# First attention: value products in 64x64 tiles, swapped query halves, another order of the masks

## The edit

Value products of full height are gone: every value product is a 64x64 tile, fed by one half of the rows. The pieces of the two units are interleaved so that one row half works on one unit's bank while the other row half works on the other's; then they are exchanged, each behind a wait for the other's last piece into that bank (`beats`, `ebbs`). Where all queries of a piece are needed, one matmul streams both query halves. In the scores the query halves of every second head swap column halves of the array in the first token tile (`y`), with a mask turned in the same way for VectorE (`turnedmask`). VectorE masks bank 2 ahead of bank 0; the next unit's scores start when banks 1 and 2 are masked, and wait for bank 0 at their fifth piece. The counts of several semaphores follow; those lines are left out below.

```diff
@@ attention_plan
-    a.isold, a.isnew = G.many(2, 128)
+    a.isold, a.isnew, a.turnedmask = G.many(3, 128)
...
@@ attention_pe, scores
-        past(e, s["masked"], 3 * i)
+        past(e, s["masked"], 3 * i - 1)
         for p, qt, j, last in ((0, 0, 0, 0), (1, 1, 0, 0), (0, 0, 1, 0), (1, 1, 1, 1), (0, 1, 0, 0), (1, 0, 0, 0),
                                (0, 1, 1, 1), (1, 0, 1, 1)):
...
             if (p, qt, j) == (1, 0, 0):
-                e.wait_ge(*s["early"](i + 1))
+                e.wait_ge(*s["early"](2 * i + 2))
+            if (p, qt, j) == (0, 1, 0):
+                past(e, s["masked"], 3 * i)
             k0 = 256 * (n % 2 ^ p)
             for x in range(2):
-                k1, k2 = (64 * x, 192 + 64 * x) if qt else (0, 64 + 64 * x)
-                m = e.matmul(o[64 * x:64 * x + 64, k1:k2], q[r, 256 * c + 128 * qt + 64 * x:256 * c + 128 * qt + 64 * x + 64],
+                y = x if qt else x ^ j
+                k1, k2 = (64 * y, 192 + 64 * y) if qt else (0, 64 + 64 * y)
+                m = e.matmul(o[64 * x:64 * x + 64, k1:k2], q[r, 256 * c + 128 * qt + 64 * y:256 * c + 128 * qt + 64 * y + 64],
                              kt[r, k0 + k1:k0 + k2], start=True, stop=True)
-                done(m, s["half"], last and x == 1)
-                done(m, s["early"], (p, qt, j, x) == (0, 0, 1, 1))
+                done(m, s["half"], last)
+                done(m, s["early"], (p, qt, j) == (0, 0, 1))
@@ attention_pe, values
-        def whole(u):
-            pt, bank = a.PT[u % 2], a.Ob[u % 2]
-            for part, tile, q in ((0, 0, 1), (1, 0, 0), (2, 1, 1)):
-                at = 256 if part else 0
-                for r in range(2):
-                    x = pt[:, 512 * part:512 * part + 512].rearrange("p (a r q) -> p r a q", a=2, r=2)[:, r, :, 64 * q:64 * q + 64]
-                    o = bank[64 * r:64 * r + 64, at:at + 256].rearrange("p (a q) -> p a q", a=2)[:, :, 64 * q:64 * q + 64]
-                    e.matmul(o, v[:, 128 * tile + g0:128 * tile + g0 + 64], x, start=False, stop=False)
-
-        def half(u, part, tile, rows, q, first, last, *ends):
-            pt, at = a.PT[u % 2], 256 if part else 0
+        def piece(u, part, rows, qs, *ends, first=False, last=False):
+            pt, at, tile = a.PT[u % 2], 256 if part else 0, part // 2
             for r in range(2):
-                x = pt[rows, 512 * part:512 * part + 512].rearrange("p (a r q) -> p r a q", a=2, r=2)[:, r, :, 64 * q:64 * q + 64]
-                o = a.Ob[u % 2][64 * r:64 * r + 64, at:at + 256].rearrange("p (a q) -> p a q", a=2)[:, :, 64 * q:64 * q + 64]
-                m = e.matmul(o, v[rows, 128 * tile + g0:128 * tile + g0 + 64], x, start=first, stop=last)
+                turned = r == 1 and part == 0
+                for q, w in [(q, 64) for q in qs] if turned or len(qs) == 1 else [(0, 128)]:
+                    p = 64 * (q ^ turned)
+                    x = pt[rows, 512 * part:512 * part + 512].rearrange("p (a r q) -> p r a q", a=2, r=2)[:, r, :, p:p + w]
+                    o = a.Ob[u % 2][64 * r:64 * r + 64, at:at + 256].rearrange("p (a q) -> p a q", a=2)[:, :, 64 * q:64 * q + w]
+                    m = e.matmul(o, v[rows, 128 * tile + g0:128 * tile + g0 + 64], x, start=first and q == qs[0], stop=last)
                 for end in ends:
-                    done(m, s[end], r == 1)
+                    done(m, s[end])
...
-        half(i, 0, 0, low, 0, True, False)
-        half(j, 1, 0, high, 1, True, False, "beats")
-        half(i, 2, 1, low, 0, False, False, "beats")
-        whole(i)
-        whole(j)
+        piece(i, 0, low, (0, 1), first=True)
+        piece(j, 1, high, (0, 1), first=True)
+        piece(i, 2, low, (0, 1))
+        piece(j, 0, high, (1,))
+        piece(j, 2, high, (1,), "beats")
+        piece(i, 1, low, (0,), "ebbs")
         e.wait_ge(*s["beats"](2 * n + 2))
-        half(j, 0, 0, low, 0, False, False)
-        half(i, 1, 0, high, 1, False, True, "values")
-        half(j, 2, 1, low, 0, False, True, "values")
+        piece(j, 2, low, (0, 1))
+        e.wait_ge(*s["ebbs"](2 * n + 2))
+        piece(i, 1, high, (0, 1))
+        piece(j, 1, low, (0,))
+        piece(i, 0, high, (1,))
+        piece(j, 0, low, (0,))
+        piece(i, 2, high, (1,), "values", last=True)
+        piece(j, 0, low, (1,), "values", last=True)
...
@@ attention_dve, mask and masks
             if bank == 2:
-                at, src, m, col = 512 + 128 * x, a.Sb[2][:, 128 * x:128 * x + 128], k.C["mwin"][:, 128:256], x
+                at, src, m, col = 512 + 128 * x, a.Sb[2][:, 128 * x:128 * x + 128], a.turnedmask if x % 2 else k.C["mwin"][:, 128:256], x
...
         mask(i, 1)
+        mask(i, 2)
         mask(i, 0)
-        mask(i, 2)
...
@@ attention_act, outputs
-        e.wait_ge(*s["values"](v + 1))
+        e.wait_ge(*s["values"](4 * m + 4))
@@ attention_pool, once at the start
+    for x in range(2):
+        e.wait_ge(*s["zero"](2 + x))
+        e.tensor_copy(a.turnedmask[64 * x:64 * x + 64, :],
+                      k.C["mwin"][64 - 64 * x:128 - 64 * x, 128:256]).then_inc(s["zero"].sem, 1)
+    e.wait_ge(*s["zero"](4))
```

More of the change, by code:

```diff
@@ L418, in attention_plan @@
     u = a.units
-    a.s = sems(k, "a", zero=2, part=5, keys=a.groups // 2, early=u, half=3 * u, merged=2 * u, masked=3 * u, shift=u, sshift=u, exps=u, sexp=u, inv=u, norm=2 * u, turn=2 * u,
-               even=u, odd=2 * u, values=u, o=u, side=len(a.uses), free=len(a.uses), out=a.groups, y=NB, yread=NB, x=NB)
-    a.s |= again(k, "soft", summed=("gather", u), beats=("sel", 2 * a.groups))
+    a.s = sems(k, "a", zero=4, part=5, keys=a.groups // 2, early=2 * u, half=6 * u, merged=2 * u, masked=3 * u, shift=u, sshift=u, exps=u, sexp=u, inv=u, norm=2 * u, turn=2 * u,
+               even=u, odd=2 * u, values=2 * u, o=u, side=len(a.uses), free=len(a.uses), out=a.groups, y=NB, yread=NB, x=NB)
+    a.s |= again(k, "soft", summed=("gather", u), beats=("sel", 2 * a.groups), ebbs=("mT", 2 * a.groups))
     return a
@@ L598, in attention_dve @@
     e.wait_ge(*s["part"](4))
-    e.wait_ge(*s["zero"](2))
+    e.wait_ge(*s["zero"](4))
     def project(step, n):
@@ L604, in project @@
         if step != "v":
-            past(e, s["half"], 6 * (n - 1) if step == "q1" else 6 * (n - 2))
+            past(e, s["half"], 12 * (n - 1) if step == "q1" else 12 * (n - 2))
         if step == "q1":
@@ L616, in project @@
             m = n // 2
-            past(e, s["values"], 4 * (m + 1 - a.nv))
+            past(e, s["values"], 8 * (m + 1 - a.nv))
             bv = w["bv"][:, 64 * g:64 * g + 128].unsqueeze(1).broadcast_to([P, 2, 128])
@@ L626, in merge @@
         tiles = a.Sb[bank].rearrange("p (h t w) -> p t h w", h=2, t=2)
-        e.wait_ge(*s["half"](3 * i + (1 if bank == 1 else 3)))
+        e.wait_ge(*s["half"](6 * i + (2 if bank == 1 else 6)))
         e.copy_predicated(tiles[:, 0], old.bitcast(I32), tiles[:, 1]).then_inc(s["merged"].sem, 1)
@@ L632, in mask @@
         sm, mx = a.Sm[i % 2], a.mxs[i % 4]
-        e.wait_ge(*(s["half"](3 * i + 3) if bank == 2 else s["merged"](2 * i + 2 - bank)))
+        e.wait_ge(*(s["half"](6 * i + 6) if bank == 2 else s["merged"](2 * i + 2 - bank)))
         for x in range(4 if bank == 2 else 2):
             if bank == 2:
-                at, src, m, col = 512 + 128 * x, a.Sb[2][:, 128 * x:128 * x + 128], k.C["mwin"][:, 128:256], x
+                at, src, m, col = 512 + 128 * x, a.Sb[2][:, 128 * x:128 * x + 128], a.turnedmask if x % 2 else k.C["mwin"][:, 128:256], x
             else:
@@ L647, in parted @@
         e.wait_ge(*s["turn"](2 * t + 1))
-        past(e, s["values"], t - 1)
+        past(e, s["values"], 4 * (t // 2))
         for j, is_ in enumerate((a.isold, a.isnew)):
@@ L723, in project @@
         e.wait_ge(*s["side"](a.uses["q0", n] + 1))
-        past(e, s["half"], 6 * (n - 1))
+        past(e, s["half"], 12 * (n - 1))
         for c in range(2):
@@ L738, in turned @@
         e.wait_ge(*s["turn"](2 * i + 2))
-        past(e, s["values"], i - 1)
+        past(e, s["values"], 4 * (i // 2))
         e.activation(a.PT[i % 2][:, 0:512], a.Tb[i % 2][1][:, :], ACT.Copy, bias=0.0, scale=1.0).then_inc(s["even"].sem, 1)
```

## The program it belongs to

```python
q = (x @ Wq.T + bq).reshape(B, S, H, HD).transpose(0, 2, 1, 3)
k = (x @ Wk.T + bk).reshape(B, S, HK, HD).transpose(0, 2, 1, 3)
v = (x @ Wv.T + bv).reshape(B, S, HK, HD).transpose(0, 2, 1, 3)
k = jnp.repeat(k, G, axis=1)
v = jnp.repeat(v, G, axis=1)
scores = jnp.einsum('bhqd,bhkd->bhqk', q, k) * scale
allowed = (qi >= kj) & (qi - kj < WINDOW)
scores = jnp.where(allowed[None, None], scores, neg)
logits = jnp.concatenate([scores, sink], axis=-1)
probs = jax.nn.softmax(logits, axis=-1)[..., :-1]
o = jnp.einsum('bhqk,bhkd->bhqd', probs, v)
return o.transpose(0, 2, 1, 3).reshape(B, S, H * HD) @ Wo.T + bo
```

## Baseline

| | |
|---|---|
| time, median of 3 (us) | 3948.97 (3941.9 to 3952.2) |
| profiled execution (us) | 3953.98 |
| its span (us) | 3952.1 |
| TensorE matmuls busy | 3602.9 us, 91% |
| VectorE busy | 3077.4 us, 78% |
| ScalarE busy | 2233.6 us, 57% |
| GpSimd busy | 1441.8 us, 36% |
| mean granted TensorE clock | 0.943 |

### One profiled run, no edit

The page is one execution under the profiler, slowest core; times in us unless marked ns, Lnnn a source line. Parts: engine busy times, 40 slices in busy tenths (PEclk is TensorE's granted clock), DMA queues, the critical chain, the costliest instruction groups (busy, mean ns, idle before and its releaser), DMA issues.

```text
span 3952.1 us, 92331 instructions
## 1 busy us (share of the span) xinstructions
PE 3602.9 (91%) x32126; PEld 2504.2 (63%) x32126; DVE 3077.4 (78%) x11272; ACT 2233.6 (57%) x6991; POOL 1441.8 (36%) x1739
## 2 busy tenths in 40 slices
PE   7999999999999999989989978989887999899855
PEld 5888888888888876656654433334555666555533
DVE  6888888888888876667769986776885787788761
ACT  5888888888888863237764434433333222377611
POOL 2444444444444430025538855530100000222117
PEclk8999999999999999969999989999996999799958
DMA  3000000000000002201000000000000000000023
GB/s 127 2 2 3 2 2 2 2 2 3 2 2 3 2 30 71 89 29 52 2 1 0 0 11 1 1 0 1 1 1 33 1 1 1 1 34 1 23 59 48
DMA packets 30891, 64.48 MB, mean 16 GB/s; under 512 B 3424, under 2 KB 19808, under 8 KB 29152
## 3 DMA queue, kind: packets, MB, share of 16 engines
q1 hardware_dynamic: 24288, 52.29, 3.8%
q0 software_dynamic: 6144, 6.30, 1.0%
HBM read 49.93 MB, written 8.65 MB: 15 GB/s over the span
## 4 chain that ended last, share of the span: by engine, by line
PE 67%; DVE 19%; issue 5%; ACT 5%; POOL 2%; DMA 1%; DVEq 0%; POOLq 0%; ACTq 0%; SPq 0%
PE ps L176 8%; PE ps L494 8%; PE ps L518 6%; PE ps L473 5%; PE ps L533 4%; PE ps L540 3%; PE ps L1669 3%; PE ps L1640 3%; PE ps L1638 3%; PE ps L2280 2%; PE ps L2293 2%; DVE gbbc L2332 2%; PE ps L1009 2%; DVE gbbc L2321 2%; DVE gbbc L2327 2%
## 5 line engine op out<-in xcount | busy, mean ns | idle before, releaser
L640 DVE CUSTOM_DVE_ANT_0 T<-ps,C 128x128 f32<-128x128 f32 x2048 | 451.0, 285 | 0.0
L733 ACT ACTIVATE T<-T 128x128 f32<-128x128 f32 x1024 | 397.6, 394 | 19.5 <-DVE T L660 19.5
L733 ACT ACTIVATE W<-T 128x128 f32<-128x128 f32 x1024 | 397.6, 394 | 4.8 <-DVE T L660 4.7
L494 PE MATMUL ps<-T 64*64 64x192 f32 (+2 forms) x8192 | 354.1, 296 | 20.6 <-DVE T L640 20.6
L650 DVE COPY_PREDICATED W<-gbbc,ps 128x512 f32<-128x512 int32 x512 | 342.3, 721 | 3.4 <-PE ps L176 2.7
L494 PEld LDWEIGHTS ps<-T 64*64 64x64 f32 x8192 | 274.6, 134 | 95.3 <-issue 65.2
L822 POOL TENSOR_TENSOR W<-W,T 128x512 f32<-128x512 f32 x256 | 260.9, 1040 | 127.9 <-DVE T L667 127.9
L176 PE MATMUL ps<-C,T 128*128 128x128 f32 (+1 forms) x1620 | 262.2, 299 | 49.7 <-DVE T L307 18.9
L822 POOL TENSOR_TENSOR T<-T 128x512 f32<-128x512 f32 x256 | 260.8, 1040 | 127.1 <-DVE T L667 127.1
L1236 POOL TENSOR_TENSOR QK<-T,QK 128x512 fp32r<-128x512 f32 x128 | 162.2, 1276 | 380.4 <-ACT T L1196 259.6
L1175 ACT ACTIVATE T<-ps 128x384 f32<-128x384 f32 (+1 forms) x512 | 236.0, 550 | 68.4 <-PE ps L960 68.4
(11 more groups left out here) (420 smaller groups left out, 9106.5 us busy)
## 6 DMA issues: line engine op xcount, KB each, us to landing
T<-crow_dram SPq DMA_DIRECT2D x128, 128.0 KB, 3.0
W<-in_l1f_dram SPq DMA_DIRECT2D x1, 6152.0 KB, 18.5
W<-in_l0a_dram SPq DMA_DIRECT2D x1, 5172.5 KB, 25.5
W<-in_l2f_dram SPq DMA_DIRECT2D x1, 3160.0 KB, 10.5
W<-in_l3f_dram SPq DMA_DIRECT2D x1, 3076.0 KB, 10.0
W<-in_sm_dram SPq DMA_DIRECT2D x1, 2729.0 KB, 9.3
W<-in_l0f_dram SPq DMA_DIRECT2D x1, 2256.0 KB, 29.7
X<-in_x_dram SPq DMA_DIRECT2D x1, 2048.0 KB, 8.2
```

The costliest lines, as they stand in the source:

```text
L494: m = e.matmul(o[64 * x:64 * x + 64, k1:k2], q[r, 256 * c + 128 * qt + 64 * x:256 * c + 128 * qt + 64 * x + 64], kt[r, k0 + k1:k0 + k2], s ...
L640: done(e.tensor_tensor_reduce(sm[:, at:at + 128], src, m, 1.0, -3.0e38, ALU.add, ALU.max, mx[:, col:col + 1]), s["masked"], x == (3 if ban ...
L733: done(e.activation(a.Pr[i % 4][:, at:at + w_], a.Sm[i % 2][:, at:at + w_], ACT.Exp, bias=a.ngs[i % 4][:, c:c + 1], scale=a.scale, accum_o ...
```

## A guess before measuring

The prediction took TensorE to bound the first attention (busy 494.69 of 500 us). Score and value gains summed to about 0.38 us a round, x128 49 us on 3949, giving 3900 us, range 3870 to 3945.

## Measured

About level: a run takes 0.4% less time than it did.

| | before | after |
|---|---|---|
| time, median (us) | 3948.97 (13 runs, 3941.01 to 3959.77) | 3935.14 (13 runs, 3930.73 to 3942.58) |
| ratio to before, 95% interval | | 0.996 [0.9947, 0.9972] |
| profiled execution (us), its span | 3953.98, 3952.1 | 3932.30, 3930.5 |
| TensorE matmuls busy (us) | 3602.9 | 3571.8 |
| VectorE busy (us) | 3077.4 | 3064.1 |

The change makes the kernel 14 us faster, 0.4%; 49 us were forecast.

The account below looks back on a forecast made before the run.

Parts of the forecast that it names:

- the sum: First attention, whole round: about 0.38 us saved, over 128 rounds 49 us on 3949.
- VectorE's slack: First attention: VectorE, busy 431 of 500 us, keeps 1.5 us of slack a round.
- Scores: Score matmuls: both column halves stream 576 columns, where the longer had 640; 0.12 us less a unit, 0.24 us a round.
- Values: Value products: 2.65 us become 2.43 us in tiles, plus an exchange wait of 0.1; net gain about 0.1 to 0.2 us.
- The last mask: Before the second scores: VectorE ends it just 0.15 us ahead of them, so shorter values would make them wait.
- The new mask order: VectorE's masks before the second scores: two of three banks free two masks, 0.4 us, earlier; no new wait expected.
- The wait of TensorE on its own results at the exchange of the row halves: Inside the value products: the exchange adds this wait, estimated at 0.1 us.
- The way to the slower side: Value products: if bound by records, 54 at 61 ns take 3.3 us, not 2.65; about 4010 us; slower 0.11.

## Afterwards

### Why the prediction was wrong

**The main cause.** The change frees TensorE 0.48 us in each round of the attention (one sequence and key head, 128 rounds in all), but TensorE then waits for ScalarE to empty the one PSUM bank of the query, key and value projections, which takes back 0.35 us: the gap from output projection to the next projection grew from 1.73 to 1.97 us, and that projection from 0.44 to 0.54. When ScalarE empties that bank one step earlier, both go back, and the changed kernel takes 3886.12 us instead of 3935.14; the same step in the kernel before changes nothing (ratio 1.0013 [0.9996, 1.0029]). What is kept, 0.13 us in each of 128 rounds, is the measured 14 us, within a few us.

**The step that failed** is the sum: 0.38 us a round times 128 rounds. It let all that the tiles free reach the end, after it had looked at VectorE's slack alone. The wait for ScalarE, 0.35 us a round as it turned out, was put at nothing: ScalarE's share of the stage, 423 of 500 us, was read as room. But its work stands in a chain that begins when the values end and runs 4.57 us to the copy that empties the bank. Before, that chain ended 0.26 us ahead of the first matmul that needs the bank and just in time for that matmul's weight load, which started 0.05 us after it. Its start moved by only 0.05 us against that of the value products (2.64 to 2.59 us), probably because ScalarE now waits for the values of both units; a signal for each unit was not tried. A gain of 0.38 us, laid beside these numbers, could not have come through whole.

**Scores, forecast at 0.24 us a round for 576 columns instead of 640 in the longer column half:** the direction was right and the size a little too large. By their own records, first to last, the first scores fell from 1.098 to 1.015 us and the second from 1.097 to 0.999, 0.18 us together. The forecast took 1.9 ns a column, the rate of the full-height value products; the scores' own 1.01 us for 640 columns would have given 1.6 ns and 0.20 us. In addition the scores wait longer on TensorE's own results, where one wait now covers both column halves: their weight loads stood idle there for 0.15 and 0.12 us, and for 0.08 before. What that wait costs was not tried alone.

**Values, forecast at 0.1 to 0.2 us a round net:** right in size. From their second record to their last they fell from 2.415 to 2.222 us, 0.19 us. From the start of the values to the start of the second scores it is 0.40 us (2.804 to 2.401), but that holds the wait for the masks too, and 0.10 us by which one value record ran ahead before.

**The last mask, read as ending 0.15 us ahead of the second scores:** this was already the wait, and not a lead. With the new value products and the old masks alone, the second scores' weight load again started 0.12 us after the last mask, the value products were 0.16 us shorter and the wait behind them 0.18 us longer, and the kernel took 3955.08 us. That this wait went, with the new order of the masks, is a gain that the sum did not count: from the last value record to the second scores 0.284 us became 0.174, 0.11 us a round. With 0.18 for the scores and 0.19 for the values this is the 0.48 us that TensorE was freed, within 0.01 us; the two terms of the sum alone came to 0.37 of the forecast 0.38.

**The new mask order removes that wait:** right in seven rounds of eight, and it was needed. In these the weight load of the second scores stood idle 0.09 us before, 0.27 us with the new value products and the old masks, and not at all after. In every eighth round the second scores still wait for the masks, 1.07 us where it was 1.27.

**The wait of TensorE on its own results at the exchange of the row halves, put at 0.1 us, for which no row was given:** the weight loads stood 0.18 us there. This took the place of two gaps of 0.17 us at the weight loads where the old order went from 64x64 to 128x64 tiles and back. The Trainium skill, TensorEngine Tiling (Array Packing), Key Properties, says that a change of tiling mode drains TensorE; the two gaps agree with it, with 0.17 us each.

**The way to the slower side, small tiles bound by their number of records and not by columns:** did not come. 54 records of values take 2.26 us (in a round that does not wait for the masks), 42 ns each and not 61.

The time of 3935.14 us lies in the range of 3870 to 3945, and the direction was right, but the gain was 14 us and not the 49 that were forecast.

The Trainium skill, TensorEngine Tiling (Array Packing), PSUM Bottleneck, says that tiling speeds up TensorE but not the copies out of PSUM, which may set the time after a fourfold speedup. This case agrees at a far smaller gain of TensorE, with 0.35 us a round for one such copy; it shows besides that the place of the copy in ScalarE's order was the cost, and not its length: 0.82 us both in the changed kernel and where the copy came a step earlier.

### What to carry to other kernels

Before a gain is multiplied by the number of rounds, take each thing that the faster engine will need next and measure how long ahead of that need it is ready; the gain is cut where such a lead is used up. Measure the lead at the weight load that waits, and not at its matmul alone: here it was none for the masks' bank (weight load 0.12 us after the last mask) and none for the projections' bank (0.05 us after the copy), while the projections' matmul seemed to have 0.26 us. Parts of a change that bring nothing alone may bring much together: values alone and scores alone gave nothing, together 14 us, and with one copy moved 62 us. An in-order engine should first empty what the next engine waits for, and copy afterwards what has time; here that was worth 49 us.

### What the runs showed of the hardware that was not expected

A TensorE that is shown as 99% busy (494.69 of 500 us) can still wait in every round. The view of waits put only 5.3 us of that stretch down to VectorE, in 5 places, which are the long waits of every eighth round. But in the rounds between, too, the last mask released the second scores: their weight load started 0.12 us after it, with 0.09 us idle. In the kernel after, TensorE is shown busy for 489.93 us and its view of waits names ScalarE nowhere, while its weight loads stood 22.6 us waiting for ScalarE's copy (groups of weight loads, 700 to 1200 us: count, busy, mean ns, idle before and what ended it):

```profile
L468 PEld LDWEIGHTS ps<-W,HT 128*128 128x128 f32 x92 | 12.0, 190 | 12.0 <-ACT T L729 12.0
L464 PEld LDWEIGHTS ps<-HT,W 128*128 128x128 f32 x48 | 7.1, 188 | 10.6 <-ACT T L729 10.6
```

The Trainium skill, Perfetto Trace Analysis, section Tensor Engine Instruction, says that the profiler estimates where a matmul ends; the busy share agrees with that, 489.93 us with these 22.6 us of waiting in the same stretch. The start of the next weight load beside the end of the suspected releaser showed the wait.

A wait ahead of a projection costs more than the delay of its first matmul, here 0.25 us a round. Without one, its weights load 0.21 us ahead of its first matmul, under the last matmuls of the phase before (913.16 and 913.37 with the bank emptied earlier); with one, both start together (907.72 in the kernel after), and the projection takes 0.54 us instead of 0.44. A weight load that is held for a short time costs nothing: with the new value products alone it stood idle 0.09 us (median), where it was 0.03 with the copy moved ahead in the kernel before, and the projection still took 0.44 us. In the kernel after it stood idle 0.52 us, which cost 0.35 us a round.
